# Loads behind a head's stacks taken in quarters, and the hand-over to the state-space scan by halves of the tokens

## The diff under test

The loads: `opT` comes in four quarters behind the stacks of heads 3 to 6, `x` in four quarters on SyncE's queue behind the stacks of heads 7 to 10 (before: whole, at head 0), `out_b` with it, and a head's stack is issued ahead of the conditioning tile. The hand-over: the last input tile is copied, convolved and activated by halves of 512 tokens; `x_dbl` is finished for the first half of the tokens first; soft plus, dt, dt*u, decay, B product and scan of tiles 0 and 1 in the first row are done by halves, the scan's second half starting from the first half's last state. The transposes of `u` tile 3 move behind the last input products. Signals count two more (`made`), for the extra halves.

```diff
--- before.py
+++ after.py
+HALVED = 2
+
+
+def half_made(k, th):
+
+    return th * HALVED + k + 1
+
+
+def made(n):
+
+    return n + HALVED
...
-            sp.wait_ge(*s_fe.at(FRONT - N0_UNITS))
-            sp.dma_start(wpg_raw, opT.rearrange("(k p) c -> p k c", p=P)).then_inc(s_opl.sem, 16)
             sp.wait_ge(*s_gr.at(1))
             sp.dma_start(gate_rows, gate_st[:, :]).then_inc(s_gate.sem, 16)
             sp.wait_ge(*s_gate.at(16))
             sp.dma_start(gate_w, gate_rows.rearrange("k p -> (k p)").partition_broadcast(P)).then_inc(s_opl.sem, 16)
             for head in range(1, H):
                 place_rows(head)
-                for i, at in zip(range(COND_EARLY + COND_PACED, COND), (1, 1, 3, 4, 5, 6)):
+                done = head - 1
+                if done < H - STACKS:
+
+                    sp.wait_ge(*s_rf.at(RING_AT["probs", (done + 1) * NT - 1, 1] + 1))
+                    load_stack(done + STACKS, done % STACKS)
+                for i, at in zip(range(COND_EARLY + COND_PACED, COND), (1, 2, 3, 4, 5, 6)):
                     if at == head:
                         load_cond(i)
-                done = head - 1
-                if done < H - STACKS:
-
-                    sp.wait_ge(*s_rf.at(RING_AT["probs", (done + 1) * NT - 1, 1] + 1))
-                    load_stack(done + STACKS, done % STACKS)
+                if 1 <= head < 5:
+
+                    sp.wait_ge(*s_fe.at(FRONT - N0_UNITS))
+                    sp.wait_ge(*s_opl.at(16 * head))
+                    rows = slice(2 * (head - 1) * P, 2 * head * P)
+                    sp.dma_start(wpg_raw[:, 2 * (head - 1):2 * head, :], opT[rows, :].rearrange("(k p) c -> p k c", p=P)
+                                 ).then_inc(s_opl.sem, 16)
+                if head == 5:
+                    sp.dma_start(ob_bc, out_b.partition_broadcast(P)).then_inc(s_ob.sem, 16)
+                if 5 <= head < 9:
+
+                    sp.wait_ge(*s_cb.at(1))
+                    if head > 5:
+                        sp.wait_ge(*s_x.at(16 * (head - 5)))
+                    rows = slice(2 * (head - 5) * P, 2 * (head - 4) * P)
+                    sp.dma_start(X[:, 2 * (head - 5):2 * (head - 4), :], x[rows, :].rearrange("(n p) d -> p n d", p=P)
+                                 ).then_inc(s_x.sem, 16)
...
-            sp.wait_ge(*s_xde.at(1))
-            sp.dma_start(b_rows, xdT[DTR:DTR + NS, :]).then_inc(s_bst.sem, 16)
-            sp.wait_ge(*s_bst.at(16))
+            for th in range(TB):
+                sp.wait_ge(*s_xde.at(th + 1))
+                sp.dma_start(b_rows[:, half_of(th)], xdT[DTR:DTR + NS, half_of(th)]).then_inc(s_bst.sem, 16)
+                sp.wait_ge(*s_bst.at(16 * (th + 1)))
+                sp.dma_start(bb[:, 0, half_of(th)], b_rows[0:1, half_of(th)].rearrange("a t -> (a t)").partition_broadcast(P)
+                             ).then_inc(s_bb[0].sem, 16)
...
-                if head == 0:
-                    pool.dma_start(X, x.rearrange("(n p) d -> p n d", p=P)).then_inc(s_x.sem, 16)
-                    pool.dma_start(ob_bc, out_b.partition_broadcast(P)).then_inc(s_ob.sem, 16)
                 if 2 <= head < 6:
                     q = head - 2
-                    if q == 0:
-                        pool.wait_ge(*s_opl.at(32))
+                    pool.wait_ge(*s_opl.at(16 * (q + 2)))
...
+                    pool.wait_ge(*s_x.at(16 * (head - 5)))
...
+            def inject_half(k, th):
+                pool.wait_ge(*s_du.at(half_made(k, th)))
+                pool.wait_ge(*s_bb[0].at(16 * (th + 1)))
+                pool.tensor_tensor(dbu(k)[:, half_of(th)], U[:, k, half_of(th)], bb[:, 0, half_of(th)], ALU.mult
                                    ).then_inc(s_dbu.sem, 1)
...
+            def last_in(th):
+
+                n, columns = ND - 1, half_of(th)
+                act.wait_ge(*s_ip.at(ND + th))
+                act.wait_ge(*s_cv.at((DC - 1) * (n - 1)))
+                nc.scalar.activation(xin[:, n % 2, DC - 1 + th * 512:DC - 1 + (th + 1) * 512], ps[:, in_bank(n) + th, :], ACT.Copy
+                                     ).then_inc(s_xe.sem, 1)
+                act.wait_ge(*s_u.at(n - 1))
+                nc.scalar.activation(cv[:, n % 2, columns], ps[:, in_bank(n) + th, :], ACT.Identity,
+                                     scale=col("cw", n * DC + DC - 1), bias=col("cb", n)).then_inc(s_c0.sem, 1)
...
+            last_in(1)
+            for th in range(TB):
+                act.wait_ge(*s_cv.at((DC - 1) * (ND + th)))
+                u_tile(ND - 1, half_of(th))
+
+            def keep_x_dbl(th):
+
+                act.wait_ge(*s_xd.at(th + 1))
+                nc.scalar.activation(xdT[0:XD, half_of(th)], ps[0:XD, 4 + th, :], ACT.Copy).then_inc(s_xde.sem, 1)
+
+            keep_x_dbl(0)
...
+            def soft_half(n, th):
+
+                to, made_here = half_of(th), half_made(n, th)
+                act.wait_ge(*s_dp.at(made_here))
+                nc.scalar.activation(dtmp[n][:, to], ps[:, DT_BANK[n] + th, :], ACT.Relu, scale=-1.0,
+                                     bias=below_cap[:, n:n + 1]).then_inc(s_dm.sem, 1)
+                act.wait_ge(*s_dm.at(made_here))
+                nc.scalar.activation(dtmp[n][:, to], dtmp[n][:, to], ACT.Exp, scale=-1.0, bias=cap[:, 0:1]
+                                     ).then_inc(s_de.sem, 1)
+                act.wait_ge(*s_de.at(made_here))
+                nc.scalar.activation(dtmp[n][:, to], dtmp[n][:, to], ACT.Ln, bias=1.0).then_inc(s_dl.sem, 1)
+
+            def decay_half(n, th):
+
+                act.wait_ge(*s_dt.at(half_made(n, th)))
+                nc.scalar.activation(ps[:, 2 * n + th, :], dT[n][:, half_of(th)], ACT.Exp, scale=negA[:, n * NS:n * NS + 1]
+                                     ).then_inc(s_da.sem, 1)
...
-            soft(0)
-            soft(1)
-            decay(0, 0)
+            for th in range(TB):
+                if th:
+                    keep_x_dbl(1)
+                for n in range(HALVED):
+                    soft_half(n, th)
+                for n in range(HALVED):
+                    decay_half(n, th)
             soft(2)
-            decay(0, 1)
             soft(3)
...
+            def last_conv(th):
+                n = ND - 1
+                dve.wait_ge(*s_c0.at(ND + th))
+                for i in range(DC - 1):
+                    if i:
+                        dve.wait_ge(*s_cv.at((DC - 1) * (n + th) + i))
+                    v.scalar_tensor_tensor(out=cv[:, n % 2, half_of(th)], in0=xin[:, n % 2, i + th * 512:i + (th + 1) * 512],
+                                           scalar=col("cw", n * DC + i), in1=cv[:, n % 2, half_of(th)],
+                                           op0=ALU.mult, op1=ALU.add).then_inc(s_cv.sem, 1)
...
+            def dt_half(n, th):
+                to = half_of(th)
+                dve.wait_ge(*s_dl.at(half_made(n, th)))
+                v.scalar_tensor_tensor(out=dT[n][:, to], in0=ps[:, DT_BANK[n] + th, :], scalar=col("dtb", n),
+                                       in1=dtmp[n][:, to], op0=ALU.add, op1=ALU.max).then_inc(s_dt.sem, 1)
+                dve.wait_ge(*s_dt.at(half_made(n, th)))
+                v.tensor_tensor(U[:, n, to], U[:, n, to], dT[n][:, to], ALU.mult).then_inc(s_du.sem, 1)
+
+            def scan_half(k, th):
+                to = half_of(th)
+                dve.wait_ge(*s_da.at(half_made(k, th)))
+                dve.wait_ge(*s_dbu.at(half_made(k, th)))
+                if th:
+                    dve.wait_ge(*s_h.at(half_made(k, 0)))
+                v.tensor_tensor_scan(out=hs[:, 0, k, to], data0=ps[:, 2 * k + th, :], data1=dbu(k)[:, to],
+                                     initial=hs[:, 0, k, 511:512] if th else 0.0, op0=ALU.mult, op1=ALU.add
+                                     ).then_inc(s_h.sem, 1)
...
-            dt_and_dtu(0)
+            for n in range(HALVED):
+                dt_half(n, 0)
+            for n in range(HALVED):
+                scan_half(n, 0)
+            for n in range(HALVED):
+                dt_half(n, 1)
             dve.wait_ge(*s_ct.at(1))
             v.tensor_copy(C_nat[:, :, :], banks(4).rearrange("p (n c) -> p n c", n=NT)[:, :, DTR + NS:XD]
                           ).then_inc(s_cn.sem, 1)
-            dt_and_dtu(1)
+            for n in range(HALVED):
+                scan_half(n, 1)
             dve.wait_ge(*s_cn.at(1))
             dve.wait_ge(*s_ai.at(DL))
-            scan(0, 0)
             dt_and_dtu(2)
-            scan(0, 1)
             dt_and_dtu(3)
             scan(0, 2)
             scan(0, 3)
...
                     pe.wait_ge(*s_c0.at(n - 3 if n < DL + 2 else n - 1))
-                    in_product(n, 0)
+                    done = in_product(n, 0)
+                    if n == ND - 1:
+                        done.then_inc(s_ip.sem, 1)
                 in_product(n, 1).then_inc(s_ip.sem, 1)
-                if n >= DL:
+                if DL <= n < ND - 1:
                     x_dbl_product(n - DL)
```

(134 more changed lines are left out.)

## The program it belongs to

```python
# layer 0: q, k, v of layer_norm(x); scores, softmax, y = probs @ v
h = layer_norm(y) * (1 + scale) + shift
x = x + silu(h) @ out_w + out_b
# layer 1: xn = layer_norm(x) * (1 + scale) + shift
x_in, z = split(xn @ in_proj_w.T)
u = silu(causal_conv(x_in, 4 taps) + conv_b)
dt_r, B, C = split(u @ x_proj_w.T)                 # 64, 16, 16 columns
dt = softplus(dt_r @ dt_proj_w.T + dt_proj_b)
h_t = exp(dt_t * A) * h_{t-1} + (dt_t * u_t) * B_t # 1024 x 16 states, over the tokens
y_t = h_t . C_t + u_t * D
out = x + gate * ((y * silu(z)) @ out_proj_w.T)
```

## The kernel as it stood

| what | value |
|---|---|
| time, 3 runs | 903.62 us median (899.76 to 909.99) |
| profiled execution | 896.9 us, span 895.2 us (slowest core; the cores 885.2 to 895.2) |
| busy share of the span | PE 83%, DVE 77%, ACT 64%, POOL 64% |
| mean granted TensorE clock of the slowest core | 0.896 |

### Its profile

The page is one execution under the profiler, slowest core; times in us unless marked ns, Lnnn a source line. Parts: engine busy times, 40 slices in busy tenths (PEclk is TensorE's granted clock), DMA queues, the critical chain, the costliest instruction groups (busy, mean ns, idle before and its releaser), DMA issues.

```text
span 895.2 us, 11969 instructions; the slowest of 8 cores (885.2 to 895.2 us)
## 1 busy us (share of the span) xinstructions
PE 743.8 (83%) x4361; PEld 496.0 (55%) x4361; DVE 690.1 (77%) x831; ACT 574.2 (64%) x782; POOL 577.3 (64%) x285
## 2 busy tenths in 40 slices
PE   2997887999999999799994999986776666667688
PEld 2786654555555554578752656554454434435476
DVE  4922564767766664785848999999999889999986
ACT  5335365767677777614547677777778887777751
POOL 2601164888878888400005999999688789999940
PEclk9999898999999999899995899996555699898879
DMA  8998365243243110106001499988777979899772
GB/s 257 321 252 220 72 168 162 84 143 108 57 146 107 49 38 1 42 1 188 1 21 52 103 203 201 218 193 176 207 157 135 289 175 177 176 189 186 150 169 94
DMA packets 41106, 127.31 MB, mean 142 GB/s; under 512 B 5572, under 2 KB 5960, under 8 KB 40664
## 3 DMA queue, kind: packets, MB, share of 16 engines
q1 hardware_dynamic: 30472, 80.16, 29.2%
q0 software_dynamic: 10576, 46.40, 28.6%
HBM read 66.05 MB, written 21.04 MB: 97 GB/s over the span
## 4 chain that ended last, share of the span: by engine, by line
PE 58%; DVE 12%; issue 9%; POOL 8%; DMA 7%; ACT 6%; SPq 1%; DVEq 0%; POOLq 0%; ACTq 0%
PE ps L1400 25%; PE ps L1430 14%; PE ps L1528 7%; DVE area_h L1293 6%; PE ps L1757 5%; POOL area_s L734 5%; PE ps L1512 3%; DMA area_acc<-area_w 3%; DMA qk_keep<-k_stack 2%; DVE area_acc L1302 2%; DMA k_stack<-qk_keep 2%; POOL xdT L734 2%; DMA area_dt<-cond 1%; PE ps L1413 1%; POOL area_acc L745 1%
## 5 line engine op out<-in xcount | busy, mean ns | idle before, releaser
L734 POOL TENSOR_TENSOR area_s<-area_u,area_s 128x1024 f32<-128x1024 f32 x86 | 230.0, 2888 | 110.1 <-DVE area_u L1284 106.8
L1757 PE MATMUL ps<-ident,area_h 128*128 128x128 f32 x992 | 169.0, 325 | 90.3 <-DVE area_acc L1302 60.2
L1757 PEld LDWEIGHTS ps<-ident,area_h 128*128 128x128 f32 x992 | 137.9, 168 | 160.3 <-DVE area_acc L1302 91.5
L1293 DVE TENSOR_TENSOR_SCAN area_h<-ps,area_s 128x1024 f32<-128x1024 f32 x86 | 195.6, 2280 | 10.0 <-ACT ps L975 5.4
L886 ACT ACTIVATE area_h<-ps,mask_col 128x512 f32<-128x512 f32 x256 | 157.9, 689 | 55.3 <-PE ps L1400 53.5
L1176 DVE CUSTOM_DVE_ANT_0 area_s<-ps,area_dt 128x1024 f32<-128x1024 f32 x116 | 137.7, 1217 | 59.8 <-PE ps L1400 59.8
L677 POOL TENSOR_TENSOR area_s<-area_s,area_h 128x1024 f32<-128x1024 f32 x48 | 114.7, 2390 | 9.9 <-ACT area_h L886 3.1
L1400 PE MATMUL ps<-k_stack,q_stack 96*128 96x512 f32 x256 | 89.0, 430 | 11.7 <-DMA k_stack<-qk_keep 8.0
L1400 PE MATMUL ps<-q_stack,k_stack 98*128 98x512 f32 x256 | 90.0, 424 | 3.0 <-DMA q_stack<-max_lo 1.5
L937 ACT ACTIVATE area_w<-ps,C_nat 128x512 f32<-128x512 f32 x80 | 53.9, 688 | 41.5 <-PE ps L1757 39.9
L975 ACT ACTIVATE ps<-area_w,negA 128x1024 f32<-128x1024 f32 x64 | 71.7, 1121 | 10.5 <-DVE area_h L1293 9.9
(11 more groups left out here) (205 smaller groups left out, 1370.3 us busy)
## 6 DMA issues: line engine op xcount, KB each, us to landing
area_acc<-area_w POOLq DMA_DIRECT2D x15, 1280.0 KB, 10.3
area_s<-b_rows SPq DMA_DIRECT2D x32, 512.0 KB, 5.8
area_acc<-area_qk POOLq DMA_DIRECT2D x8, 1280.0 KB, 9.8
area_acc<-area_dt POOLq DMA_DIRECT2D x7, 1280.0 KB, 10.6
area_acc<-cond_w SPq DMA_DIRECT2D x12, 512.0 KB, 7.2
q_stack<-qk_keep SPq DMA_DIRECT2D x48, 128.0 KB, 2.6
k_stack<-qk_keep SPq DMA_DIRECT2D x48, 128.0 KB, 3.0
area_u<-cond_w SPq DMA_DIRECT2D x8, 512.0 KB, 12.0
```

The lines of the kernel that those rows point to most:

```text
L734: pool.tensor_tensor(dbu(k), U[:, k // STEPS * DL + dl, :], bb[:, q, :], ALU.mult).then_inc(s_dbu.sem, 1)
L1293: v.tensor_tensor_scan(out=hs[:, r % 2, dl, :], data0=banks(2 * (dl % 2)), data1=dbu(k), initial=0.0, op0=ALU.mult, op1=ALU.add).then_inc( ...
L1757: last = nc.tensor.transpose(ps[:, 4 + n % 2, dl * P:(dl + 1) * P], hs[:, r % 2, dl, n * P:(n + 1) * P], ident[:, :])
```

## A guess before measuring

The prediction took attention's TensorE waits and the hand-over chain into the scans as lying on the path to the end; 6 + 5 = 11 us off 903.6 gave about 893 us, range 885 to 902.

## Measured

The kernel now needs 1.2% more time.

| | before | after |
|---|---|---|
| time, median of 17 runs each | 899.79 us | 911.35 us |
| ratio of after to before, 95% interval | | 1.0125 (1.0096 to 1.0154) |
| profiled execution | 896.9 us | 917.29 us, span 914.6 us |
| spans of the cores | 885.2 to 895.2 us | 897.3 to 914.6 us |
| busy share PE, DVE, ACT, POOL | 83, 77, 64, 64% | 83, 76, 63, 63% |

A forecast was written before the change was run, and what follows sets the result against it.

The forecast's parts named there:

- the change acts in two places: Attention waits and the hand-over to the scans, both on the path to the end; claimed 6 + 5 = 11 us.
- the later loads have slack: Attention: loads moved to later heads in pieces; later stacks were said to have slack for a 512 KB piece.
- the strongest way to a slower end: Loads delay stacks or maxima rows in heads 1 to 8, broken-up ScalarE passes hold tiles 2 and 3; about 914 us.
- The forecast's fear: Attention: a denser TensorE may be granted less clock, taking some of the gain; no size given.
- The 6 us: Attention: TensorE's waits for head 3's stack, 4.9 us, and head 1's maxima row, 1.5 us, gone on this core.
- The first dt: Hand-over: first x_dbl half copied at about 459, so first half dt is made at about 463 us.
- the half scans: Hand-over: four half scans were to run from about 467 to 475 us, before tiles 2 and 3's soft plus.
- the fourth scan: Hand-over: its end was to move from 491.8 to about 486.5 us, a lead lasting to the end.
- the term of 5 us: Hand-over by halves: lead of about 5 us at the fourth scan's end, expected to last to the end.

## Review

### Why the forecast was wrong

The forecast was 893 us, 11 us faster; the kernel became 11.6 us slower.

**The main cause is the order of the conditioning tiles (512 KB of `cond_w` each) in SyncE's queue, which the forecast left out.** Besides quartering the late loads, the diff asks for each head's conditioning tile behind the wait for the head's last scores and behind six stack loads, and for the second tile of the first pair one head later. VectorE reduces one tile per head, but waits for the two of a pair together, ahead of the first. The second tile of each pair was asked for 6.9 to 7.6 us after the head's maxima rows instead of 1.4, and VectorE stood idle for it three times, 9.9 us in all on the slowest core; behind it stood the normalisation that frees TensorE's bank, and TensorE waited 13.2 us (8.0 to 13.5 over the cores). This order alone, put into the kernel before, took 914.3 us against 895.9 (ratio 1.0196). With the tiles put back ahead of the wait and the stack in the kernel after, the time was 889.2 us (ratio 0.9924), though the second tile of the first pair was still asked for a head later. With the tiles behind the stack but asked for a head earlier it was 891.0 us (ratio 0.9954): what cost was that they came late. The step that failed is the claim that the change acts in two places and that the later loads have slack: it was true of the quarters and nearly so of the stacks, but the forecast never set the time at which a tile is asked for against the time at which VectorE waits for it. What the forecast called the strongest way to a slower end named the same stretch, heads 1 to 8, and even the size (914 us), but put it on stacks and maxima rows coming late. In the kernel after no core waited for maxima rows in this stretch, and for stacks two did, 0.3 and 1.0 us. That its 914 us lie near the measured 911 is luck.

**Three short stops cost about 18 us because each also costs clock.** In the kernel before with the order alone, TensorE stood still for 2.2 us at the first stop of core 7, its granted clock then read 0.50 (1.2 of 2.4 GHz) for some 4 us before it was back at 0.98, and the head took 20.3 us instead of 15.25. The Trainium skill says in "TensorE: Matmul & The Clock Gate", Part 1, that an idle gap that is long enough sends the clock to half, and that sustained work brings it back. The trace agrees on both directions, with the 0.50 and the 0.98; the stop of 2.2 us is shorter than the gaps that the page gives as harmful, and the measurement decides. The forecast's fear was the opposite, that a denser TensorE would be granted less. Over 125 to 265 us core 0 was granted 0.98 before, 0.91 after, and 1.00 with the tiles first:

```profile
125.00:265.00 140.00, 135.46 (x1173) 78.62 (x1172) 96.59 (x188) 94.07 (x157) 107.72 (x52) 0.98 0.41 124
...
125.00:265.00 140.00, 124.87 (x1033) 70.73 (x1033) 89.00 (x165) 82.28 (x138) 90.50 (x43) 0.91 0.41 117
...
125.00:265.00 140.00, 139.23 (x1233) 81.17 (x1233) 101.49 (x196) 98.96 (x166) 113.13 (x53) 1.00 0.47 138
```

**The gain from the late loads was about right, but its two errors cancel.** The forecast took the waits for head 3's stack (4.9 us) and head 1's maxima rows (1.5 us) as gone, about 6 us. After, nothing is left of them but 0.3 and 1.0 us for a stack on two cores. With the tiles put back ahead of the stack and the rest of the change in place the ratio was 0.9924, with the halves alone 0.9984, so the late loads are worth about 0.6%, 5 us. Their gain was hidden under the stops. The 6 us were the waits of the core that waited longest, taken at their length. With the halves alone the cores waited only 1.9 to 3.9 us, 3.0 on average, and yet the stretch around these waits took 5.1 us longer on average than with the late loads moved and the tile first. A wait for the stack costs clock too: on core 1 before, the granted clock read 0.66 over 138 to 143 us and 0.57 over 143 to 147. That the shorter waits of the other cores and the clock which the forecast left out nearly make up for each other is luck.

**The gain from the halves was sized at 5 us and is 2.** The first dt does come 7.6 us earlier, 8.4 us after the last input product instead of 16.0, as forecast. But what sets the row's first transposes is tile 3's soft plus, not tile 0's. It needs a bank that VectorE frees by copying C out, and that copy now comes after both tiles' second halves: 19.4 us after the last product, against 18.5 before (473.31 less 454.84). Tile 3's projection follows in 3.8 us, with the clock at 0.50 from 482 us on (before it read 0.50 from 473 us on), and its soft plus starts at 23.6 us (25.9 before). So on core 1 the lead shrinks from 7.6 us at the first dt to 2.3 there and 2.6 at the first transposes; on the other cores it is 1.6 to 2.1 at the transposes. This chain is read from the traces; no run moved the copy of C. Counted from the last input product, the forecast had the half scans end after about 20 us and the fourth scan after 31.6; they ended after 22.2 and 34.3. So the term of 5 us was mis-sized in its tail, the wait for the bank of tile 3. With the halves alone the kernel took 894.5 us, ratio 0.9984 (0.9958 to 1.0011), which fits 2 us and is by itself not clear of nothing. What was won stays: from there to the end the slowest cores take 402.0 us against 403.3.

The sum by ratios: order +2.0%, late loads -0.6%, halves -0.2%, together +1.2%, and 1.25% was measured.

### What to carry to other kernels

When loads are moved in a queue that works in order, list everything in that queue whose place relative to a wait changes, not only the load that the change is about, and compare for each the moment it is asked for plus its landing time with the first wait for it, which can stand well ahead of its use: with the order alone, 5.1 us of landing met a wait 2.4 us away. Here the wait was for a pair of tiles, a head before the second was reduced; a signal for each tile would give the second a head more time (an argument from the order of the code, not tried). A small load that VectorE waits for can stop TensorE if the next instruction in VectorE's order frees a bank. When a chain is cut into halves, follow the last consumer (here the fourth scan of the row) and not the first.

### What the runs showed of the hardware

A stop of TensorE of 2.2 us was enough to lose clock: the granted clock read 1.00 up to 154 us, 0.66 in 154 to 158, 0.50 in 158 to 162 though TensorE was busy all 4 us, and 0.98 in 162 to 166 (core 7 of the kernel before with the order alone). That stop cost 5 us, the two of 4.5 us on the same core cost 7 us each; 11.2 us of waits went with about 18 us lost.

A reduction on VectorE that had waited for a tile's transfer could take longer than the others. Each core reduces six tiles between 120 and 270 us. Over the eight cores of the two kernels with late tiles, the 48 reductions that waited took 1.22 to 3.37 us; every one that did not wait, in all kernels, took 1.22 us. On core 3 after, that is 5.3 us on top of the 9.9 us of idle time. The cause was not tried.

Cores of one chip did not share one clock. In the profiled execution after, between 128 and 143 us, before the first of the stops, cores 2 to 5 were granted 0.81 and cores 0, 1, 6 and 7 were granted 1.00. "TensorE: Matmul & The Clock Gate" of the Trainium skill, Part 1, has such a 13/16 step for dense work on three cores of a die and says that it takes the whole die; here cores 2 and 3 had it and 0 and 1 of the same die did not, so the measurement decides. Why these cores had it was not tried, and the causes above don't rest on it: with the order alone, where the loss was 2.0%, all eight cores were granted 0.91 to 0.94 over 125 to 265 us, and in the kernel after the cores that had 1.00 before the first stop show the same three waits.
